# Last stage of a two-layer kernel: early small loads, a norm in two groups of tiles, two experts turned early, a tail in two groups

## The chip, the cores and the metric

The kernel runs on one core of a Trainium2 chip. The metric is the device time of one execution in microseconds (us); the median of several executions counts. Engines: TensorE (PE; PEld is its load of the stationary operand), VectorE (DVE), ScalarE (ACT), GpSimd (POOL) and SyncE (SP), which issues the DMA transfers. Each engine works its own instructions in order, and semaphores tie them together.

## The reference, cut to what matters

Two layers over x (16 x 56 tokens, width 128, so 896 tokens in 7 tiles of 128) with a context of 16 x 1500 rows. Each layer is a cross-attention and an expert layer. The change concerns the last projection of the second attention and everything after it:

```python
# end of the second attention: heads joined, 1024 -> 128; x is the residual
x = x + attn_out @ Wout
h = layernorm(x)                      # then the expert layer on h
logits = h @ gate_w.T + expert_bias   # 8 experts
weights = softmax(logits); top 2 kept and divided by their sum + 1e-6
for e in range(8):
    hid = gelu(h @ w_up[e].T)         # 128 -> 512
    out = out + gate[e] * (hid @ w_down[e].T)   # 512 -> 128
result = layernorm(out) + h + x
```

## The kernel before, in words

`build` runs the phases one behind the other, each a block in which every engine has its own list of instructions; a block begins when all engines have ended the one before. The last two are `phase_attention1` (the second attention, 16 batches: two written out, twelve in a loop, two written out) and `phase_ffn1`, the last stage.

In `phase_attention1` SyncE issues the first context load (L1085) and then, batch by batch, waits for GpSimd's signal `y_ready` and issues the next (L1088). The attention's last work is that of batch 15: two groups of output products (L1378), a division on VectorE (L1192, L1193), four transposes (L1386) and ScalarE's copy into AT1 (L1271).

In `phase_ffn1` SyncE first issues the small loads: the gate matrix gw, its bias eb and four pieces of Wout (L1525 to L1530), all counted in `small_in`, then all of the 8 experts' `up` (L1532) and `down` (L1533), 2 MB each, counted in `w_in`. TensorE waits for the small loads, transposes gw (L1652), and does the output projection of the seven token tiles (L1666, 8 products each, two pieces each in the trace). VectorE adds each to x_nat (L1558). Then comes `layer_norm` over all seven tiles: statistics (L225), aggregates (L228), epsilon (L230), ScalarE's root (L1619), reciprocal (L232), normalising into h_nat (L234).

While that runs TensorE turns expert 0's weights (`weights(0)`: four transposes of up at L1657, four of down at L1661), which ScalarE and VectorE copy out (L1617, L1552, L1555). The normed rows are transposed in two groups of tiles, 0 to 3 and 4 to 6 (L1675). Three copies of them are made: h_hi on ScalarE (L1625), the whole value hT (L1567) and the remainder h_lo (L1568) on VectorE. The router's product (L1681) works on hT, the experts' hidden products on h_hi and h_lo: each value is held as a high and a low part, so each product is three (L1708 to L1710).

The expert loop: in round e TensorE turns expert e+1's weights, does expert e's 8 hidden pieces (4 chunks by 2 halves of the tokens, 24 products, each followed by a gelu on ScalarE, L1635) and the output products of expert e-1 (L1693, 56 in the trace), which VectorE takes into acc with the gate as factor (L1602, L1604). VectorE computes the gates (top 2 and softmax, L1573 to L1588) ahead of its rounds; ScalarE does the exponential (L1627) ahead of its first gelu.

At the end VectorE adds h_nat to x_nat (L1608), norms acc over seven tiles, adds x_nat (L1610), and one store writes 448 KB (L1535).

All PSUM traffic of the stage goes through a `Ring` of eight banks: the list `names` gives each piece its place, place k uses bank k mod 8, `full` says that TensorE filled it, `free` that its reader is done. TensorE waits at `claim` for the piece eight places earlier to be free.

Of the kernel before, what the change touches and what calls it, by code (L numbers as in the profile page):

```python
# [5 lines left out]
F32 = mybir.dt.float32  # L6
# [142 lines left out]
def build(nc, A, out):  # L149
# [4 lines left out]
    with ExitStack() as outer:  # L154
# [61 lines left out]
        with ExitStack() as l1:  # L216
            AT1 = tensor(l1, "AT1", [128, NJ, NTOK])
            phase_attention1(nc, A, sem, sems, ps, locals(), ctx_rows)
            phase_ffn1(nc, A, sem, sems, ps, locals(), out_tok)
# [27 lines left out]
def transposed_tiles(h):  # L247
    return range(0, 4) if h == 0 else range(4, TT)

# [741 lines left out]
def phase_attention1(nc, A, sem, sems, ps, T, ctx_rows):  # L991
# [9 lines left out]
    with ExitStack() as st:  # L1001
# [80 lines left out]
        with nc.Block() as block:  # L1082
            @block.sync
            def _(sp):
                sp.dma_start(ctx[:], ctx_rows[0]).then_inc(ctx_in, 16)  # L1085
                with sp.Fori(1, B) as b:
                    sp.wait_ge(y_ready, b)
                    sp.dma_start(ctx[:], ctx_rows[b]).then_inc(ctx_in, 16)  # L1088
# [389 lines left out]
def phase_ffn1(nc, A, sem, sems, ps, T, out_tok):  # L1478
# [4 lines left out]
    with ExitStack() as st:  # L1483
        def sb(name, shape, dt=F32):
            return st.enter_context(nc.sbuf_tensor(name, shape, dt))
        wout = sb("g_wout", [128, NJ, D])
        gw = sb("g_gw", [E1, D])
        gwT = sb("g_gwT", [128, E1])
        eb = sb("g_eb", [128, E1])
# [16 lines left out]
        w_in, small_in, out_done = sem("g_w_in"), sem("g_small_in"), sem("g_out_done")  # L1506
        var_ready, root_done, own, norm_ready, exp_ready, exp_done, result_ready = (
            sem("g_" + n) for n in "var_ready root_done own norm_ready exp_ready exp_done result_ready".split())
        up_hi_ready, h_hi_ready = sem("g_up_hi_ready"), sem("g_h_hi_ready")
        full, free = sems("g_full", 8), sems("g_free", 8)  # L1510
        names = [("gT",)] + [("o", t) for t in range(TT)] + [("upT", 0), ("downT", 0)] \
            + [("T", h) for h in range(2)] + [("lg",)]
        for e in range(E1 + 1):
# [4 lines left out]
            if e:  # L1518
                names += [("y", e - 1, h) for h in range(2)]
        ring = Ring(list(range(8)), names, full, free)  # L1520

        with nc.Block() as block:
            @block.sync
            def _(sp):
                sp.dma_start(gw[:], A["L1_ffn_gate_w"]).then_inc(small_in, 16)  # L1525
                sp.dma_start(eb[:], A["L1_ffn_expert_bias"].rearrange("(a n) -> a n", a=1).broadcast_to((128, E1))).then_inc(small_in, 16)
                wout_rows = A["L1_xattn_Wout"].rearrange("(j r a d) n -> r a d j n", r=2, a=2, d=HD1)
                for r in range(2):
                    for a in range(2):
                        sp.dma_start(wout[HD1 * r:HD1 * (r + 1)].rearrange("d (j a) n -> d a j n", a=2)[:, a],  # L1530
                                     wout_rows[r, a]).then_inc(small_in, 16)
                sp.dma_start(up[:], A["L1_ffn_w_up"].rearrange("e (k p) d -> p e k d", p=128)).then_inc(w_in, 16)  # L1532
                sp.dma_start(down[:], A["L1_ffn_w_down"].rearrange("e p i -> p e i")).then_inc(w_in, 16)  # L1533
                sp.wait_ge(result_ready, 1)
                sp.dma_start(out_tok, acc[:]).then_inc(out_done, 16)  # L1535
                sp.wait_ge(out_done, 16)

            @block.vector
            def _(v):
# [16 lines left out]
                for t in range(TT):  # L1556
                    bank, fr, u = take(("o", t))
                    nc.vector.tensor_tensor(x_nat[:, t, :], x_nat[:, t, :], ps[:, bank, 0:D], ALU.add).then_inc(fr, 1)  # L1558
                v.wait_ge(fr, u + 1)
                layer_norm(v, chain, var_ready, root_done, 1, x_nat, h_nat, T["stats"], T["mv"], T["rstd"])  # L1560
                v.sem_inc(norm_ready, 1)
                weights(0)
                for h in range(2):
                    bank, fr, u = take(("T", h))
                    n = 128 * len(transposed_tiles(h))
                    v.wait_ge(h_hi_ready, h + 1)
                    nc.vector.tensor_copy(hT[:, 512 * h:512 * h + n], ps[:, bank, 0:n])  # L1567
                    nc.vector.tensor_tensor(h_lo[:, 512 * h:512 * h + n], ps[:, bank, 0:n],  # L1568
                                            h_hi[:, 512 * h:512 * h + n].bitcast(F32), ALU.subtract).then_inc(fr, 1)
# [21 lines left out]
                for e in range(E1 + 1):  # L1591
                    if e + 1 < E1:
                        weights(e + 1)
                    if e == 0:
                        continue
# [12 lines left out]
                chain.link(nc.vector.tensor_tensor(x_nat[:], x_nat[:], h_nat[:], ALU.add))  # L1608
                layer_norm(v, chain, var_ready, root_done, 2, acc, acc, T["stats"], T["mv"], T["rstd"])
                nc.vector.tensor_tensor(acc[:], acc[:], x_nat[:], ALU.add).then_inc(result_ready, 1)  # L1610

            @block.scalar
            def _(act):
# [4 lines left out]
                act.wait_ge(var_ready, 1)  # L1618
                nc.scalar.activation(T["rstd"][:], T["rstd"][:], ACT.Sqrt).then_inc(root_done, 1)  # L1619
                weights(0)  # L1620
                for h in range(2):
                    bank, fu, fr, u = ring(("T", h))
                    act.wait_ge(fu, u + 1)
                    n = 128 * len(transposed_tiles(h))
                    nc.scalar.activation(h_hi[:, 512 * h:512 * h + n], ps[:, bank, 0:n], ACT.Copy).then_inc(h_hi_ready, 1)  # L1625
                act.wait_ge(exp_ready, 1)
                nc.scalar.activation(lg[:], lg[:], ACT.Exp).then_inc(exp_done, 1)  # L1627
                for e in range(E1):
                    if e + 1 < E1:
                        weights(e + 1)  # L1630
                    for k in range(KI):
                        for h in range(2):
                            bank, fu, fr, u = ring(("h", e, k, h))
                            act.wait_ge(fu, u + 1)
                            nc.scalar.activation(H[e % 2][:, k, h * HALF:(h + 1) * HALF], ps[:, bank, 0:HALF],  # L1635
                                                 ACT.Gelu).then_inc(fr, 1)
                act.wait_ge(var_ready, 2)
                nc.scalar.activation(T["rstd"][:], T["rstd"][:], ACT.Sqrt).then_inc(root_done, 1)

            @block.tensor  # L1640
            def _(pe):
# [21 lines left out]
                for t in range(TT):  # L1663
# [5 lines left out]
                pe.wait_ge(w_in, 32)  # L1669
                weights(0)  # L1670
                pe.wait_ge(norm_ready, 1)
                for h in range(2):
                    bank, fu = claim(("T", h))
                    for k, t in enumerate(transposed_tiles(h)):
                        last = nc.tensor.transpose(ps[:, bank, 128 * k:128 * (k + 1)], h_nat[:, t, :], ident)  # L1675
                    last.then_inc(fu, 1)
                for h in range(2):
                    copied(("T", h))
                bank, fu = claim(("lg",))
                for t in range(TT):  # L1680
                    last = nc.tensor.matmul(ps[:, bank, E1 * t:E1 * (t + 1)], hT[:, 128 * t:128 * (t + 1)], gwT[:],  # L1681
                                            start=True, stop=True)
                last.then_inc(fu, 1)

# [13 lines left out]
                for e in range(E1):  # L1698
# [4 lines left out]
                    for k in range(KI):  # L1703
                        for h in range(2):
                            bank, fu = claim(("h", e, k, h))
                            chunk, tok = slice(128 * k, 128 * (k + 1)), slice(h * HALF, (h + 1) * HALF)
                            o = ps[:, bank, 0:HALF]
                            nc.tensor.matmul(o, up_hi[e % 2][:, chunk], h_hi[:, tok], start=True, stop=False)  # L1708
                            nc.tensor.matmul(o, up_hi[e % 2][:, chunk], h_lo[:, tok], start=False, stop=False)  # L1709
                            nc.tensor.matmul(o, up_lo[e % 2][:, chunk], h_hi[:, tok], start=False, stop=True).then_inc(fu, 1)  # L1710
                    if e:
                        outputs(e - 1)
# [43 lines left out]
```

## Time and profile before

| | us |
|---|---|
| median of 3 runs | 1502.07 (1501.69 to 1505.23) |
| the profiled execution, its own time | 1505.35 |
| its span, first to last instruction | 1503.2 |
| TensorE busy in the span | 1403.3 (93%) |
| VectorE, ScalarE, GpSimd busy | 990.8, 872.5, 331.8 |
| mean granted TensorE clock | 0.961 of full |

The profile is of one execution. Times in it are us from the start of the span. A row of the instructions in order of time gives start, duration, engine, line, operation, output and inputs, and in brackets how long the engine was idle before and what it waited for. The granted clock is 1.00 at 2.4 GHz and 0.50 at 1.2 GHz.

### The profile page before, as it was taken

Reading aid. Unit: us, or ns where it says so; the run is one execution under the profiler, and the core shown is the slowest. Engines: PE = TensorE matmul, PEld = TensorE weight load, DVE = VectorE, ACT = ScalarE, POOL = GpSimd, SP = SyncE. Lnnn points to the kernel's source line nnn. Section 1 sums busy time; section 2 is a strip of 40 time slices with the busy share of each in tenths; the row PEclk is TensorE's granted clock in tenths of the full one; section 3 lists DMA queues with packets and bytes.
Section 4 is the critical chain, followed back from the end, with each engine's and each line's share of the span. In section 5 each row is a group of like instructions: output and inputs, shape, how many; then the busy total and the mean of one; then the engine's idle time right before and its main releaser. Section 6 shows DMA issues by size and latency. Waiting matters only on the chain. (4 is left out here: it accounts for less than half of the span.)

```text
span 1503.2 us, 27825 instructions
## 1 busy us (share of the span) xinstructions
PE 1403.3 (93%) x9571; PEld 1105.7 (74%) x9571; DVE 990.8 (66%) x2199; ACT 872.5 (58%) x1276; POOL 331.8 (22%) x395
## 2 busy tenths in 40 slices
PE   4799999999999777799999999999999999996996
PEld 2477777777777544478888888888888888885996
DVE  4877777777775374577776777767777667732323
ACT  2466666666656215367667667677677676661442
POOL 4111111111110102523234342244232343000000
PEclk8999999999999798599999999999999999998898
DMA  3553543543532100100000000000000000004000
GB/s 91 121 127 83 131 115 82 133 112 84 135 88 62 42 1 21 41 13 10 22 22 21 20 2 18 20 20 20 18 3 20 20 20 1 1 1 126 1 1 13
DMA packets 24023, 70.83 MB, mean 47 GB/s; under 512 B 7288, under 2 KB 11520, under 8 KB 23840
## 3 DMA queue, kind: packets, MB, share of 16 engines
q1 hardware_dynamic: 23968, 70.09, 17.9%
q8 instruction: 35, 0.57, 0.1%
q14 instruction: 20, 0.16, 0.0%
HBM read 32.75 MB, written 0.46 MB: 22 GB/s over the span
## 5 line engine op out<-in xcount | busy, mean ns | idle before, releaser
L1202 DVE TENSOR_TENSOR b_P_lo<-ps,b_P_hi 125x896 fp32r<-125x896 f32 x192 | 208.7, 1087 | 87.8 <-ACT ps L1288 86.0
L1287 ACT ACTIVATE b_P_hi<-ps 125x896 fp32r<-125x896 f32 x192 | 176.0, 916 | 153.6 <-PE ps L1433 153.4
L1160 DVE TENSOR_REDUCE b_mx<-ps 128x1 f32<-128x500 f32 x336 | 216.4, 672 | 32.7 <-PE ps L1339 31.4
L512 DVE TENSOR_REDUCE a_mx<-ps 128x1 f32<-128x500 f32 x336 | 208.5, 673 | 41.0 <-PE ps L651 40.8
L605 ACT ACTIVATE a_P<-ps 125x896 f32<-125x896 f32 x192 | 169.6, 916 | 70.3 <-PE ps L705 34.8
L1288 ACT ACTIVATE ps<-ps 125x896 f32<-125x896 f32 x192 | 175.3, 913 | 0.0
L1423 PE MATMUL ps<-b_Q_hi,b_yT_hi 128*125 128x448 f32 x384 | 165.8, 432 | 1.1 <-DVE b_P_lo L1202 0.6
L1397 PE MATMUL ps<-b_P_hi,b_y_hi 125*128 125x448 f32 x384 | 164.6, 429 | 0.8 <-DVE b_P_lo L1202 0.8
L684 PE MATMUL ps<-a_P,a_vals 125*64 125x224 f32 x1536 | 159.4, 357 | 0.0
L1116 POOL TENSOR_SCALAR b_y<-b_ctx,b_c_mv 125x128 f32<-125x128 f32 x192 | 150.0, 796 | 7.4 <-POOL b_c_mv L1107 7.4
L1432 PE MATMUL ps<-b_Q_lo,b_yT_hi 128*125 128x448 f32 x384 | 141.1, 367 | 0.0
L1433 PE MATMUL ps<-b_Q_hi,b_yT_lo 128*125 128x448 f32 x384 | 140.8, 367 | 0.0
L1398 PE MATMUL ps<-b_P_lo,b_y_hi 125*128 125x448 f32 x384 | 140.7, 366 | 0.0
L684 PEld LDWEIGHTS ps<-a_P,a_vals 125*64 125x64 f32 x1536 | 104.6, 137 | 48.2 <-issue 17.0
L1399 PE MATMUL ps<-b_P_hi,b_y_lo 125*128 125x448 f32 x384 | 139.8, 364 | 0.0
L705 PE MATMUL ps<-a_q_rows,a_k_parts 97*125 97x224 f32 x768 | 134.6, 306 | 2.0 <-ACT a_P L605 1.8
L651 PE MATMUL ps<-a_k_bf,a_q_bf 128*128 128x500 bf16 x336 | 113.7, 384 | 9.0 <-DVE a_mx L512 5.4
L1339 PE MATMUL ps<-b_yT_bf,b_Q_bf 128*128 128x500 bf16 x336 | 117.8, 395 | 3.5 <-DVE b_yT_lo L1155 2.0
L705 PEld LDWEIGHTS ps<-a_q_rows,a_k_parts 97*125 97x125 f32 x768 | 107.5, 190 | 8.6 <-ACT a_P L605 3.1
L467 POOL TENSOR_TENSOR a_q_bf<-cst,qT 128x896 bf16<-128x896 f32 x16 | 27.1, 1693 | 334.4 <-DVE a_negm L515 334.4
L1100 POOL COPY h_nat<-AT 64x448 f32 (+1 forms) x32 | 17.8, 557 | 343.9 <-DVE b_Q_lo L1150 262.5
L1397 PEld LDWEIGHTS ps<-b_P_hi,b_y_hi 125*128 125x128 f32 x384 | 72.9, 190 | 12.8 <-issue 1.5
(246 smaller groups left out, 2433.6 us busy)
## 6 DMA issues: line engine op xcount, KB each, us to landing
a_k_parts<-a_k_hi SPq DMA_DIRECT2D x128, 187.5 KB, 4.0
a_ctx<-in_ctx_dram SPq DMA_DIRECT2D x16, 750.0 KB
a_k_parts<-a_k_lo SPq DMA_DIRECT2D x64, 187.5 KB, 3.8
b_ctx<-in_ctx_dram SPq DMA_DIRECT2D x16, 750.0 KB
g_down<-in_L_ffn_w_down_dram SPq DMA_DIRECT2D x1, 2048.0 KB, 15.9
wkv_raw<-in_L_xattn_Wkv_dram SPq DMA_DIRECT2D x1, 1024.0 KB, 5.2
f_w<-in_L_ffn_routed_w_dram SPq DMA_DIRECT2D x2, 256.0 KB, 4.1
wq_raw<-in_L_xattn_Wq_dram SPq DMA_DIRECT2D x1, 512.0 KB, 6.0
```

The source lines that it names most:

```text
L512: nc.vector.tensor_reduce(mx[:, name[2], c:c + 1], ps[:, bank, 0:CH], AX.X, ALU.max).then_inc(free, 1)
L605: nc.scalar.activation(P[t % PB0][:].rearrange("p (a g) c -> p a (g c)", a=2), scores, ACT.Exp, scale=SCALE).then_inc(exp_done[t % 2], 1)
L684: last = nc.tensor.matmul(ps[GROUP * a:GROUP * (a + 1), 4, GQ * h:GQ * (h + 1)], vals[s][:, t, g, :], P[t % PB0][:, g, :], start=(t == 0 a ...
L705: last = nc.tensor.matmul(ps[0:KP, 2 * (t % 2) + g // 2, (g % 2) * GQ:(g % 2 + 1) * GQ], k_parts[s][:, g, KP * t:KP * (t + 1)], q_rows[s][ ...
L1116: last = nc.gpsimd.tensor_scalar(y[:, t, :], ctx[:, t, :], c_mv[:, t, 0:1], c_mv[:, t, 1:2], ALU.subtract, ALU.mult)
L1160: nc.vector.tensor_reduce(mx[:, c, j:j + 1], ps[:, bank, 0:CH], AX.X, ALU.max).then_inc(fr, 1)
L1202: nc.vector.tensor_tensor(P_lo[what % PB][:], ps[0:KP, 2 * k:2 * k + 2, 0:HALF], P_hi[what % PB][:].bitcast(F32), ALU.subtract).then_inc(l ...
L1287: nc.scalar.activation(P_hi[t % PB][:], ps[0:KP, 2 * k:2 * k + 2, 0:HALF], ACT.Exp, scale=SCALE)
L1288: nc.scalar.activation(ps[0:KP, 2 * k:2 * k + 2, 0:HALF], ps[0:KP, 2 * k:2 * k + 2, 0:HALF], ACT.Exp, scale=SCALE).then_inc(exp_done[k], 1)
L1397: nc.tensor.matmul(o, y_hi[s][:, t, :], P_hi[t % PB][:, h, :], start=(t == 0), stop=False)
L1423: nc.tensor.matmul(o, hi, Q_hi[s][i][:, cols], start=True, stop=False)
L1432: nc.tensor.matmul(o, hi, Q_lo[s][i][:, cols], start=False, stop=False)
```

## The change

Five things, all in or for the last stage.

1. **Small loads.** gw, eb and the four pieces of Wout are held from before the second attention on, and SyncE issues them there, behind the first context load. The last stage's SyncE list starts with the weights, in two parts: experts 0 and 1 of up and of down (`first_in`), then experts 2 to 7 (`w_in`).
2. **Norm in two groups.** VectorE adds, measures and norms tiles 0 to 3 as soon as they are there, and tiles 4 to 6 in a second round. `norm_ready` is counted twice, ScalarE takes the root twice. h_lo gets a semaphore of its own (`h_lo_ready`), and the whole value hT is copied after it.
3. **Order on TensorE.** Projections of tiles 0 to 5, turn of expert 0, projection of tile 6, transposes of group 0, turn of expert 1, expert 0's four hidden pieces of the first half, transposes of group 1, router, expert 0's four hidden pieces of the second half; then the loop from expert 1. `names` follows this order. ScalarE does all eight gelus of expert 0 ahead of the exponential.
4. **x_nat + h_nat** goes from VectorE's tail to GpSimd, right after the norm.
5. **Tail in two groups.** The last norm's statistics and aggregates of a group follow its last accumulations, and normalising, adding and storing are done for tiles 0 to 3 and then for tiles 4 to 6.

Core of the diff:

```diff
@@ phase_attention1, SyncE @@
                 sp.dma_start(ctx[:], ctx_rows[0]).then_inc(ctx_in, 16)
+                small_in, wout = T["g_small_in"], T["wout"]
+                sp.dma_start(T["gw"][:], A["L1_ffn_gate_w"]).then_inc(small_in, 16)
+                ...
+                        sp.dma_start(wout[...], wout_rows[r, a]).then_inc(small_in, 16)
                 with sp.Fori(1, B) as b:
@@ phase_ffn1, SyncE @@
-                sp.dma_start(up[:], ...).then_inc(w_in, 16)
-                sp.dma_start(down[:], ...).then_inc(w_in, 16)
-                sp.wait_ge(result_ready, 1)
-                sp.dma_start(out_tok, acc[:]).then_inc(out_done, 16)
+                for arrived, e in ((first_in, slice(0, 2)), (w_in, slice(2, E1))):
+                    sp.dma_start(up[:, e], up_rows[:, e]).then_inc(arrived, 16)
+                    sp.dma_start(down[:, e], down_rows[:, e]).then_inc(arrived, 16)
+                for h in range(2):
+                    t = transposed_tiles(h)
+                    sp.wait_ge(result_ready, h + 1)
+                    sp.dma_start(out_tok[:, t.start:t.stop], acc[:, t.start:t.stop]).then_inc(out_done, 16)
+            @block.gpsimd
+                pool.wait_ge(norm_ready, 2)
+                nc.gpsimd.tensor_tensor(x_nat[:], x_nat[:], h_nat[:], ALU.add).then_inc(x_ready, 1)
@@ VectorE, front @@
-                for t in range(TT): ... x_nat += ps
-                layer_norm(v, chain, ..., 1, x_nat, h_nat, ...)
-                weights(0)
-                for h in range(2): hT copy, h_lo
+                residual(transposed_tiles(0))      # add and statistics, tile by tile
+                moments(0, x_nat)                  # aggregates, epsilon
+                normalise(0, 1, x_nat, h_nat).then_inc(norm_ready, 1)
+                residual(range(4, TT - 1))
+                weights(0)
+                residual(range(TT - 1, TT))
+                moments(1, x_nat)
+                low_part(0)                        # h_lo of group 0
+                normalise(1, 2, x_nat, h_nat).then_inc(norm_ready, 1)
+                full_part(0)                       # hT of group 0
+                weights(1)
+                low_part(1)
+                full_part(1)
@@ ScalarE, front @@
+                root(0, 1); weights(0); high_part(0); root(1, 2); weights(1); high_part(1)
+                for h in range(2):
+                    for k in range(KI):
+                        gelu(0, k, h)
                 act.wait_ge(exp_ready, 1)
@@ TensorE, front @@
+                for t in range(TT - 1):
+                    output_projection(t)
+                pe.wait_ge(first_in, 32)
+                weights(0)
+                output_projection(TT - 1)
+                transpose(0)
+                weights(1)
+                copied(("upT", 0))
+                pe.wait_ge(h_lo_ready, 1)
+                for k in range(KI):
+                    hidden(0, k, 0)
+                transpose(1)
+                router: tiles 0 to 3 after copied(("T", 0)), 4 to 6 after copied(("T", 1))
+                pe.wait_ge(h_lo_ready, 2)
+                for k in range(KI):
+                    hidden(0, k, 1)
+                pe.wait_ge(w_in, 32)
+                for e in range(1, E1): ...
@@ VectorE, tail @@
+                        if e == E1: bn_stats of the group's tiles of acc; moments(h, acc)
-                chain.link(nc.vector.tensor_tensor(x_nat[:], x_nat[:], h_nat[:], ALU.add))
-                layer_norm(v, chain, ..., 2, acc, acc, ...)
-                nc.vector.tensor_tensor(acc[:], acc[:], x_nat[:], ALU.add).then_inc(result_ready, 1)
+                v.wait_ge(x_ready, 1)
+                for h in range(2):
+                    chain.link(normalise(h, 3 + h, acc, acc))
+                    nc.vector.tensor_tensor(acc[:, cols], acc[:, cols], x_nat[:, cols], ALU.add).then_inc(result_ready, 1)
```

## Rows read from the trace of the kernel before

**Rows 1.** Stretches: us, busy time and count by engine, granted clock, DMA share, GB/s.

```profile
1359.38:1362.00 2.62, 0.00 (x1) 0.00 (x0) 0.00 (x0) 1.83 (x2) 0.00 (x0) 0.99 0.02 2
1362.00:1372.20 10.20, 6.24 (x29) 6.22 (x30) 0.46 (x2) 0.00 (x0) 0.00 (x0) 0.50 0.84 237
1372.20:1386.00 13.80, 10.47 (x94) 10.23 (x93) 5.20 (x27) 0.69 (x2) 0.00 (x0) 0.99 0.48 168
1386.00:1399.50 13.50, 10.15 (x39) 9.39 (x40) 8.74 (x45) 4.46 (x7) 0.00 (x0) 0.50 0.01 2
1402.54:1414.52 11.98, 11.98 (x90) 11.63 (x89) 2.41 (x6) 5.43 (x11) 0.00 (x0) 1.00 0.00 0
1491.93:1503.20 11.27, 0.00 (x0) 0.00 (x0) 7.34 (x28) 0.21 (x1) 0.00 (x0) 0.64 0.14 41
```

**Rows 2.** Instructions in order of time, start of the last stage.

```profile
1359.42 0.55 ACT L1271 ACTIVATE AT<-ps 128x448 f32<-128x448 f32 x1 [4.14 <-PE ps L1386]
...
1360.23 1.28 ACT L1619 ACT_TABLE_LOAD   x1 [0.27 <-PEq L1082]
...
1364.10 0.77 SPq L1532 DMA_DIRECT2D g_up<-in_L_ffn_w_up_dram  x1
...
1365.96 0.27 PE L1652 MATMUL ps<-cst,g_gw 8*128 8x8 f32 x1 [6.58 <-DMA g_wout<-in_L_xattn_Wout_dram]
...
1366.16 15.64 PE L1666 MATMUL ps<-g_wout,AT 128*128 128x128 f32 x112
...
1374.69 0.29 DVE L1558 TENSOR_TENSOR x_nat<-x_nat,ps 128x128 f32<-128x128 f32 x1 [1.50 <-PE ps L1666]
...
1382.16 1.45 DVE L225 BATCH_NORM_STATS2 stats<-x_nat 128x6 f32<-128x128 f32 x7
1383.64 0.58 DVE L228 BATCH_NORM_AGGREGATE mv<-stats 128x2 f32<-128x6 f32 x7
...
1384.94 1.89 DVE L234 TENSOR_SCALAR h_nat<-x_nat,mv,rstd 128x128 f32<-128x128 f32 x7
...
1388.09 1.13 ACT L1625 ACTIVATE g_h_hi<-ps 128x512 fp32r<-128x512 f32 x2 [2.94 <-PE ps L1675]
1388.79 0.69 DVE L1567 COPY hT<-ps 128x512 f32<-128x512 f32 x1 [0.45 <-ACT g_h_hi L1625]
...
1391.11 3.13 PE L1681 MATMUL ps<-g_gwT,hT 128*128 128x8 f32 x14 [2.41 <-issue]
...
1397.38 0.25 ACT L1627 ACTIVATE g_lg<-g_lg 128x56 f32<-128x56 f32 x1 [6.86 <-DVEq L1578]
```

**Rows 3.** Instructions in order of time, the end.

```profile
1491.97 0.87 DVE L1604 SCALAR_TENSOR_TENSOR g_acc<-ps,g_gate,g_acc 128x128 f32<-128x128 f32 x3 [1.56 <-PE ps L1693]
...
1498.70 1.09 DVE L1610 TENSOR_TENSOR g_acc<-g_acc,x_nat 128x896 f32<-128x896 f32 x1
1499.82 0.40 SPq L1535 DMA_DIRECT2D out_dram<-g_acc  x1
```

**Rows 4.** Chain that ended last, in order of time: start, us, what.

```profile
1408.27 6.25 PE ps L1693 x56
```

**Rows 5.** DMA issues: engine, operation, count, KB each, us to landing.

```profile
g_down<-in_L_ffn_w_down_dram SPq DMA_DIRECT2D x1, 2048.0 KB, 15.9
...
out_dram<-g_acc SPq DMA_DIRECT2D x1, 448.0 KB, 3.0
...
g_up<-in_L_ffn_w_up_dram SPq DMA_DIRECT2D x1, 0.5 KB, 9.9
```

**Rows 6.** GpSimd's groups by line: busy us, mean ns, idle before.

```profile
L1130 POOL TENSOR_TENSOR b_y_lo<-b_y,b_y_hi 125x1536 fp32r<-125x1536 f32 x16 | 56.0, 3498 | 3.0 <-POOL b_y_hi L1127 3.0
```

**Rows 7.** Stretches with a change of the clock, earlier in the kernel.

```profile
41.00:44.40 3.40, 3.34 (x10) 1.73 (x10) 2.42 (x6) 0.49 (x1) 0.00 (x0) 0.50 0.28 56
502.00:505.20 3.20, 0.91 (x5) 0.54 (x5) 1.16 (x6) 0.70 (x2) 0.00 (x0) 1.00 0.00 0
505.30:525.70 20.40, 14.03 (x53) 11.90 (x54) 12.15 (x65) 2.77 (x3) 4.06 (x15) 0.50 0.23 77
```

More of the change, by code:

```diff
@@ L248, in transposed_tiles, with row_range @@
     return range(0, 4) if h == 0 else range(4, TT)
+def row_range(h):
+    return slice(128 * transposed_tiles(h).start, 128 * transposed_tiles(h).stop)
 def phase_queries(nc, A, sem, sems, ps, T):
@@ L1517, in phase_ffn1 @@
                 names += [("h", e, k, h) for k in range(KI) for h in range(2)]
-            if e:
-                names += [("y", e - 1, h) for h in range(2)]
+            names += [("y", e - 1, h) for h in range(2)]
         ring = Ring(list(range(8)), names, full, free)
@@ L1555, in weights @@
                     nc.vector.tensor_copy(downT[e % 3][:], ps[:, bank, :]).then_inc(fr, 1)
[L1556 to L1561, printed above, removed]
-                weights(0)
@@ L1563, in _ @@
[L1563 to L1569, printed above, removed]
+                stats, mv, rstd = T["stats"], T["mv"], T["rstd"]
@@ new lines, in moments, with normalise @@
+                def moments(h, src):
+                    tiles = transposed_tiles(h)
+                    for t in tiles:
+                        last = v.bn_aggr(mv[:, t, :], stats[:, t, :])
+                    chain.link(last)
+                    cols = slice(tiles.start, tiles.stop)
+                    v.tensor_scalar(rstd[:, cols], mv[:, cols, 1], LN_EPS, None, ALU.add).then_inc(var_ready, 1)
+                def normalise(h, n, src, dst):
+                    tiles = transposed_tiles(h)
+                    cols = slice(tiles.start, tiles.stop)
+                    v.wait_ge(root_done, n)
+                    chain.link(v.reciprocal(rstd[:, cols], rstd[:, cols]))
+                    for t in tiles:
+                        last = v.tensor_scalar(dst[:, t, :], src[:, t, :], mv[:, t, 0:1], rstd[:, t:t + 1],
+                                               ALU.subtract, ALU.mult)
+                    return last
@@ new lines, in residual, with low_part @@
+                def residual(tiles):
+                    for t in tiles:
+                        bank, fr, u = take(("o", t))
+                        nc.vector.tensor_tensor(x_nat[:, t, :], x_nat[:, t, :], ps[:, bank, 0:D], ALU.add).then_inc(fr, 1)
+                        v.wait_ge(fr, u + 1)
+                        last = v.bn_stats(stats[:, t, :], x_nat[:, t, :])
+                    chain.link(last)
+                def low_part(h):
+                    bank, fr, u = take(("T", h))
+                    cols, n = row_range(h), 128 * len(transposed_tiles(h))
+                    v.wait_ge(h_hi_ready, h + 1)
+                    nc.vector.tensor_tensor(h_lo[:, cols], ps[:, bank, 0:n], h_hi[:, cols].bitcast(F32),
+                                            ALU.subtract).then_inc(h_lo_ready, 1)
@@ new lines, in full_part @@
+                def full_part(h):
+                    bank, fr, u = take(("T", h))
+                    nc.vector.tensor_copy(hT[:, row_range(h)], ps[:, bank, 0:128 * len(transposed_tiles(h))]).then_inc(fr, 1)
+                residual(transposed_tiles(0))
+                moments(0, x_nat)
+                normalise(0, 1, x_nat, h_nat).then_inc(norm_ready, 1)
+                residual(range(4, TT - 1))
+                weights(0)
+                residual(range(TT - 1, TT))
+                moments(1, x_nat)
@@ L1606, in _ @@
                         v.wait_ge(fr, u + 1)
-                chain.link(nc.vector.tensor_tensor(x_nat[:], x_nat[:], h_nat[:], ALU.add))
-                layer_norm(v, chain, var_ready, root_done, 2, acc, acc, T["stats"], T["mv"], T["rstd"])
-                nc.vector.tensor_tensor(acc[:], acc[:], x_nat[:], ALU.add).then_inc(result_ready, 1)
+                        if e == E1:
+                            for t in transposed_tiles(h):
+                                last = v.bn_stats(stats[:, t, :], acc[:, t, :])
+                            chain.link(last)
+                            moments(h, acc)
+                v.wait_ge(x_ready, 1)
+                for h in range(2):
+                    tiles = transposed_tiles(h)
+                    cols = slice(tiles.start, tiles.stop)
+                    chain.link(normalise(h, 3 + h, acc, acc))
+                    nc.vector.tensor_tensor(acc[:, cols], acc[:, cols], x_nat[:, cols], ALU.add).then_inc(result_ready, 1)
             @block.scalar
@@ L1632, in _ @@
                         for h in range(2):
[L1633 to L1638, printed above, removed]
+                            gelu(e, k, h)
+                for h in range(2):
+                    root(h, 3 + h)
             @block.tensor
@@ L1662, in weights, with output_projection @@
                     last.then_inc(fu, 1)
-                for t in range(TT):
+                def output_projection(t):
                     bank, fu = claim(("o", t))
@@ L1668, in _, with transpose @@
                     last.then_inc(fu, 1)
[L1669 to L1672, printed above, removed]
+                def transpose(h):
                     bank, fu = claim(("T", h))
+                    pe.wait_ge(norm_ready, h + 1)
                     for k, t in enumerate(transposed_tiles(h)):
@@ L1696, in outputs @@
                         last.then_inc(fu, 1)
-                for e in range(E1):
+                pe.wait_ge(w_in, 32)
+                for e in range(1, E1):
                     if e + 1 < E1:
@@ L1704, in _ @@
                         for h in range(2):
[L1705 to L1712, printed above, removed]
+                            hidden(e, k, h)
+                    outputs(e - 1)
                 outputs(E1 - 1)
```

81 lines of the change are left out of this document (53 added, 28 removed).

## Prediction

> **What bounds the kernel now.** I read the mean busy time by stretch first, then the instructions in order of time from the end of the second attention to the end, then the chain of waits. In the expert loop TensorE has no pause at all: 11.98 us busy of 11.98, at the full clock [rows 1]. The change doesn't touch that loop from the second expert on, so its time can only come from the two ends of the stage.
>
> At the front end, the last ScalarE copy of the attention starts at 1359.42 and takes 0.55; the new stage begins 0.26 later with a table load of 1.28 (1360.23) [rows 2]. TensorE's first instruction there comes at 1365.96, after the small loads, and the projections start at 1366.16. The clock had fallen to half (1.2 GHz) at 1362.0 and came back at 1372.2 [rows 1]. The projections end at 1381.8, the norm of all seven tiles then runs alone on VectorE until 1386.83, and the clock falls again at 1386.0 and is back at 1399.5 [rows 1, 2]. At the back end TensorE stops at 1491.93 and 11.27 us of VectorE and one store follow [rows 1, 3].
>
> **Base of the sum.** The profiled execution took 1505.35 us, its span 1503.2; the median of the three runs is 1502.07. I sum a saving in the span and take it off the median. So the same forecast for a profiled execution as slow as this one would stand 3.3 higher.
>
> **Front end, at the full clock.** I lay out the new order from S, the first TensorE instruction. The six small loads are issued at the start of the second attention, so nothing is awaited. SyncE issues them between the first context load and its loop, whose next issue waits for y_ready: they stand behind a load and ahead of an idle queue, 0 there; as a bound, once the 5.7 us that they took here. S is about 0.3 after the last ScalarE copy (the table load's own 0.27): S = 1360.3 instead of 1365.96. The pause of TensorE before S is then about 1 us instead of 6.6.
>
> TensorE's work up to the end of expert 0's hidden products: the transpose of the gate matrix 0.27; seven projections at 1.79 each, the distance of two of VectorE's adds at full clock (0.29 busy + 1.50 idle) [rows 2], 12.5; two experts' turns, 0.44 + 0.44 each (four transposes, at 0.112 like the 128-column pieces of the output products, 6.25 for 56 [rows 4]), 1.76; seven transposes of the norm, 0.78; fourteen router pieces, 3.13 at half clock [rows 2], 1.57 at full; 24 hidden products in 11.98 - 0.88 - 6.25 = 4.85. Sum 21.7.
>
> Its waits. The fourth projection ends at S+7.4. VectorE's add 0.29 and a statistic 0.21 (1.45 for seven), four aggregates of 0.083 (0.58 for seven), 0.7 for the epsilon step, ScalarE's root and the reciprocal (what lies between the aggregates' end at 1384.22 and 1384.94) and four normalisings of 0.27 (1.89 for seven) [rows 2] with small gaps put norm_ready 1 at S+10.3; TensorE wants it after the seventh projection, at S+13.7: hidden. The last group: add 6 at S+14.2, aggregates and epsilon by S+14.8, then VectorE stands in low_part(0), which ends at S+15.6, because ScalarE's high part (1.13 for two) follows the transposes at S+14.1. TensorE, ready at S+15.0, waits 0.6 for it. Normalising is done at S+16.6, before the four hidden products end at S+18.1. The router then waits for full_part(1), which stands behind full_part(0), weights(1) and low_part(1) on VectorE (0.69 for 512 columns [rows 2], so 0.69, twice 0.69, and some 0.55 for each of the 384-column ones): S+20.1 against TensorE's S+19.3, 0.8. So waits of 1.4, and hidden products of expert 0 end at S+23.1 to 23.3 = 1383.6. Before they end at 1402.54 [rows 1]: 18.9 saved.
>
> In the old terms: 5.7 for the loads, 3.1 for projections at full clock, the pauses 4.3 (norm) and 2.4 (copies) for 1.4, and some 5 for turns, router and hidden products run at half clock.
>
> Next, ScalarE. It now has the gelus ahead of the exponential: one table load of 1.28 before the first gelu, eight of some 0.5 (5.43 for 11 instructions in an expert [rows 1]), a load, the exponential, the copy of the third expert's weights, a load. VectorE offers the exponential 3.1 us after the router's end, as here (1394.24 to 1397.38 [rows 2]), at S+23.9, but ScalarE is through with gelus and load only at about S+25.1. Eight dependent small steps at some 0.24 (the 0.7 above by three) put the gates at S+27.3. VectorE takes weights(2) only behind the gates, and the bank that it frees is wanted by the seventh hidden product of expert 1 at S+27.9, while it comes free at about S+28.1: 0.3 lost. Bounds 0 and 2.6 (two table loads fully exposed). Front end: 18.9 - 0.3 = 18.6.
>
> The first two experts' weights, 1 MB, are issued at S instead of the old fifth and sixth place. The old 4 MB needed from 1364.10 to 1380.8 (issue of up 0.77 [rows 2], then 15.9 to the landing of down [rows 5]), 16.7; a quarter of it lands at about S+6, and TensorE wants it at S+11.0. The rest lands by S+17, wanted at S+23.3. Both hidden.
>
> GpSimd's add of x_nat and h_nat: 3498 ns for 1536 columns [rows 6], so 2.0 us for 896, from S+16.6. VectorE's steps beside it all read PSUM, and the sum is wanted 100 us later: 0, bound 2.0.
>
> **Back end.** The first group's last accumulations end 2.7 us ahead of TensorE's end E (the second group's 24 pieces), so its statistics and aggregates are done by E. For the second: three accumulations 0.87 (they stay), three statistics 0.62, aggregates 0.25, epsilon and root 0.4 to E+2.3, reciprocal 0.2, four normalisings 1.08, add 0.65 (1.09 for 896 columns [rows 3], by 512), reciprocal 0.2, three normalisings 0.81, add 0.47, with gaps: E+5.65. Before: E+7.89 (1499.82), so 2.2. The full x_nat add (1.1) is part of it. The store was 448 KB, landing 3.0 after issue [rows 5]; 192 KB are left at the end. At the 290 GB/s of that transfer this saves 0.9; bounds 0 and 1.7. The first store is issued 1.6 before the second and has moved its 256 KB by then. Back end: 3.1.
>
> **Sum:** 18.6 + 3.1 = 21.7 at full clock throughout, 1480.4 on the median.
>
> **The clock.** Rows show falls in two kinds of places: 2.6 us after the last product with nothing since [rows 1], and at 505.3 after 3.2 us in which TensorE was busy 0.91 [rows 7]. That last one is the other attention's end, the twin of S: there TensorE had a short pause before its new work and the clock still fell. The new front has two thin places. One is S (busy 0.63 in the 2.6 us before, then dense). The other is the router: products of 8 columns over 2.4 us with a pause of 0.8, and the old trace stays at half clock from the router at 1391.11 [rows 2], through the transposes behind it, until 1399.5. I take one lapse as likeliest, most probably at the router. Its price: the nearest short one stood 3.4 us at half clock, 41.00 to 44.40 [rows 7], so half of it is lost, 1.7. Bounds 0 and 7.0 (the longest: 20.4 us at half clock, 14.03 busy [rows 7], half of that). Forecast: 21.7 - 1.7 = 20.0, so 1482.1.
>
> **Rivals.**
> 1. No lapse: 1480.4. For it: both thin places are short. Against: the fall at 505.3. 0.27.
> 2. A long lapse: falling at S or at the router and standing through transposes and router, as 505.30 to 525.70 stood. Price 7.0: 1487.4. For it: 1391.11 to 1396.0 without a pause and without a rise. Against: dense projections bring the clock back in 6.2 us (1366.0 to 1372.2). 0.15.
> The old trace runs router and transposes without a pause from 1391.11 to about 1396 at half clock [rows 1, 2]. By the Trainium skill (TensorE: Matmul & The Clock Gate, Part 4: PE-mode transpose) transposes don't count as busy in the way products do. By that rule the time would be this rival's, 1487.4, against 1482.1 by the nearest short lapse; the trace agrees for that stretch, but no row tells transposes from the router's products.
> 3. The weights come late: if the four loads share the DMA engines evenly, the first two land with the last, at 1360.3 + 16.7 = 1377.0 against S+11.0 = 1371.3: 5.7, so 1486.1. Against: up landed after 9.9 and down after 15.9, one after the other [rows 5]. 0.06.
> 4. Slower: the clock stays down in the expert loop. At half clock an expert's 11.98 would be at most doubled, 12 us lost for each [rows 1]. From two experts on it eats the 21.7; with three, 1480.4 + 36 = 1516. Against: the loop stands at 1.00 [rows 1]. 0.02.
> 5. The front is another wait's: the loads weren't what held TensorE, or code loading takes their place, and only the back end and part of the norm come: 1495. 0.03. No measurable change: 0.01.
>
> **The numbers.** The forecast has 0.46: one short lapse, 1482.1. Rivals 1 to 3 add 0.48. Range 1478.5 to 1488.0: from no lapse less 1.9 for gaps mis-sized, to the long lapse with 0.6 above. 0.3% (4.5 us) is about what a measurement can tell from no change; faster 0.96, same 0.02, slower 0.02.
>
> **What would show it.** TensorE's first instruction within 0.5 us of the stage's start, the seven projections in 12.5 us; the start of expert 2's loop (the turn of expert 3) near 1396 to 1398 instead of 1414.52; the granted clock between, and how long it stands at half; waits for h_lo_ready and for the copy of the second group near 0.6 and 0.8; from TensorE's end to the second store's issue 5.7 us, to the end 8.2. The prediction is wrong if the granted clock is down for over 8 us, if TensorE waits for the weights, or if the loop itself is not 12.0 us per expert.

## The result and the profile after

| | before | after |
|---|---|---|
| median, us | 1503.65 (1501.69 to 1506.94, 4 runs) | 1483.07 (1481.58 to 1487.95, 4 runs) |
| ratio to before, 95% interval | | 0.9868 [0.9843, 0.9892] |
| profiled execution, its span | 1505.35, 1503.2 | 1487.95, 1486.1 |
| ScalarE's last copy of the attention ends at | 1359.97 | 1362.22 |
| from there to the end of the span | 143.2 | 123.9 |
| TensorE's end to the end of the span | 11.3 | 8.2 |

The change makes the kernel 20.6 us faster in the median, and 20.0 was forecast. The four runs of the changed kernel lie up to 6.4 us apart, so the agreement to 0.6 says less than it seems. The row of ScalarE's copy matters for all that follows: the part of the kernel that the change doesn't touch ends 2.3 us later in the profile after, so spans can't be compared, but the stretch from that copy to the end can. It is 19.4 us shorter in this profile, which holds one piece at half clock ahead of TensorE's end, and 20.9 shorter in two more profiles of the same kernel, which hold none.

Stretches of the changed kernel (us, busy time and count of PE, PEld, DVE, ACT, POOL, granted clock, DMA share, GB/s), to be held against [rows 1]:

```profile
1361.64:1363.35 1.71, 0.82 (x8) 0.83 (x8) 0.17 (x1) 1.40 (x2) 0.00 (x0) 0.98 0.00 0
1363.35:1366.71 3.36, 3.36 (x18) 3.36 (x17) 0.58 (x2) 0.42 (x1) 0.00 (x0) 0.50 0.85 249
1366.71:1387.98 21.27, 19.70 (x156) 18.95 (x155) 13.80 (x63) 7.07 (x14) 2.13 (x1) 1.00 0.50 160
1387.98:1400.53 12.55, 12.24 (x90) 11.47 (x89) 4.50 (x17) 7.44 (x13) 0.00 (x0) 1.00 0.00 0
1400.53:1412.52 11.99, 11.99 (x91) 11.63 (x89) 3.28 (x9) 4.95 (x9) 0.00 (x0) 1.00 0.01 2
1477.87:1486.10 8.23, 0.00 (x1) 0.00 (x0) 5.47 (x22) 0.41 (x2) 0.00 (x0) 0.80 0.18 56
```

The half clock of the front end has shrunk from 10.2 and 13.5 us [rows 1] to one piece of 3.36 us. An expert takes 11.99 us as before. Expert 1's round, the first of the loop, takes 12.55.

The start of the stage, instructions in order of time, against [rows 2]:

```profile
1361.68 0.54 ACT L1288 ACTIVATE AT<-ps 128x448 f32<-128x448 f32 x1 [4.14 <-PE ps L1403]
...
1362.49 1.28 ACT L1687 ACT_TABLE_LOAD   x1 [0.27 <-PEq L1090]
...
1362.53 0.20 PE L1732 MATMUL ps<-cst,g_gw 8*128 8x8 f32 x1 [0.89 <-PEq L1090]
...
1366.24 0.29 DVE L1602 BATCH_NORM_STATS2 stats<-x_nat 128x6 f32<-128x128 f32 x1
...
1375.10 0.60 PE L1737 MATMUL ps<-cst,g_up 128*128 128x128 f32 x4
...
1379.89 0.44 PE L1761 MATMUL ps<-g_h_hi,g_up_hi 128*128 128x448 f32 x1 [0.66 <-issue]
...
1380.68 0.68 DVE L1614 COPY hT<-ps 128x512 f32<-128x512 f32 x1
...
1380.85 2.13 POOL L1555 TENSOR_TENSOR x_nat<-x_nat,h_nat 128x896 f32<-128x896 f32 x1 [97.43 <-DVE h_nat L1593]
...
1384.60 0.83 PE L1780 MATMUL ps<-g_gwT,hT 128*128 128x8 f32 x6 [0.91 <-DVE hT L1614]
...
1388.56 1.28 ACT L1710 ACT_TABLE_LOAD   x1
...
1390.14 0.21 DVE L1642 TENSOR_REDUCE g_gsum<-g_lg 128x7 f32<-128x56 f32 x1 [1.64 <-ACT g_lg L1710]
```

TensorE starts 0.31 us after ScalarE's copy. The turn of expert 0 (1375.10) follows the projections without waiting for weights; the first hidden product comes after a pause of 0.66, for h_lo, which VectorE ends at 1379.79; the router's second part waits 0.91 for hT. GpSimd's add takes 2.13 and stands beside VectorE copies of 0.68, as long as elsewhere. VectorE waits 1.64 for the exponential, since ScalarE loads its table only when the gelus are done.

The end, against [rows 3]:

```profile
1477.91 0.87 DVE L1662 SCALAR_TENSOR_TENSOR g_acc<-ps,g_gate,g_acc 128x128 f32<-128x128 f32 x3
...
1481.32 0.69 DVE L1675 TENSOR_TENSOR g_acc<-g_acc,x_nat 128x512 f32<-128x512 f32 x1
...
1482.04 1.95 SPq L1549 DMA_DIRECT2D out_dram<-g_acc  x2
...
1483.03 0.56 DVE L1675 TENSOR_TENSOR g_acc<-g_acc,x_nat 128x384 f32<-128x384 f32 x1
```

### The profile page after: what moved, and what is told of

Same layout as the page of the kernel before. It is cut to its first block and busy times, and to the rows that moved or that the text cites. A ratio compares the mean times of both kernels' runs of the same rounds, so it can differ in the third digit from the quotient of the medians.

```text
span 1486.1 us, 27837 instructions
## 1 busy us (share of the span) xinstructions
PE 1400.0 (94%) x9571; PEld 1101.6 (74%) x9571; DVE 990.9 (67%) x2203; ACT 873.4 (59%) x1279; POOL 332.9 (22%) x396
```

## The experiments

One measure serves for all the kernels: the stretch from the end of ScalarE's last copy of the attention to the end of the span, in each kernel's own profile, "the stage" below. It is needed because the place of that copy varies from 1356.31 to 1362.22 over the 14 profiles of this case, while the instructions ahead of it are the same but for the early loads' issue and, in three of them, ten added products. The second attention itself, from TensorE's first product to that copy's end, takes 781.7 to 782.4 us in each; what varies lies ahead of it. The kernel before was timed anew beside each group of runs, and its median lay between 1502.30 and 1503.65; differences of medians are taken within a group. "Lapse": a piece at half clock that begins within 5 us of TensorE's first instruction of the stage. The last column goes up to TensorE's end.

| kernel | median, us | ratio to before, 95% interval | stage, us | half clock in the stage |
|---|---|---|---|---|
| before | | | 143.2 | 10.2 and 13.5 |
| changed | 1483.07 | 0.9868 [0.9843, 0.9892] | 123.9 | lapse of 3.4 |
| change_again | 1483.26 | 0.9876 [0.9843, 0.9908] | 122.3 | none |
| change_third | 1481.33, one run | | 122.3 | none |
| loads_only | 1495.44 | 0.9953 [0.9935, 0.9971] | 136.1 | lapse of 3.4, then 13.6 |
| loads_late | 1494.09 | 0.9936 [0.9910, 0.9961] | 130.2 | 10.2, from before the start |
| tail_only | 1500.50 | 0.9982 [0.9965, 0.9999] | 140.0 | as before |
| keep_clock | 1483.25 | 0.9866 [0.9843, 0.9888] | 122.4 | none |
| turn2_early | 1484.12 | 0.9881 [0.9860, 0.9903] | 121.6 | none |
| both | 1483.31 | 0.9875 [0.9853, 0.9898] | 121.8 | none |
| both_short (the same kernel again) | 1483.54 | 0.9870 [0.9834, 0.9906] | 121.9 | none |
| router_pause | 1486.57, one run | | 126.2 | 3.5 behind the router |
| weights_whole | 1489.35 | 0.9908 [0.9885, 0.9931] | 132.2 | lapse of 3.4, then 3.4 and 6.8 |
| add_on_vector | 1482.64, one run | | 123.4 | none |

### The parts one by one

**loads_only.**

```diff
 # kernel before; phase_attention1, SyncE, behind the first context load
+    gw, eb, four pieces of wout  -> g_small_in
 # phase_ffn1, SyncE
-    gw, eb, four pieces of wout  -> small_in
```

> The kernel before with the first part alone: the six small loads issued behind the first context load of the second attention; weights, norm, order and tail as before. Theory of the sum: TensorE starts about 0.3 us after ScalarE's last copy, 5.7 earlier; its seven projections take 12.5 us at full clock, or 14.2 with one lapse of 3.4 us, instead of 15.6; the weights land some 17 us after the stage's start, so the first turn waits up to 3 us, hidden behind the norm; the pauses of the norm and the half clock behind it stay. 7 to 9 us faster than before, about 1496. Rival (the weights' landing sets the front instead): under 5 us faster. Second rival (the early loads cost the attention something): the second attention, 781.6 us from TensorE's first product to ScalarE's last copy, is longer by what is lost.

The stage is 7.2 us shorter with a lapse, the median 6.9 (ratio 0.9953). TensorE starts 0.32 after the copy, the projections end 14.5 us later, the pauses and the 13.6 us at half clock of the norm stay. So the start gives 5.7 and the higher clock in the projections 1.3 (15.8 us from TensorE's first instruction to their end before, 14.5 here). The attention takes 781.7, against 782.2: the early loads cost it nothing.

**loads_late.**

```diff
 # changed kernel; phase_attention1, SyncE
-    gw, eb, four pieces of wout
 # phase_ffn1, SyncE, ahead of up and down
+    gw, eb, four pieces of wout
```

> The changed kernel with the first part undone: the six small loads at the head of the last stage's SyncE list again, all else as changed. Theory of the sum: TensorE starts 5.7 us later, the clock falls in the long pause and the projections take 15.6 instead of 14.2: 7 us slower than the changed kernel, about 13.5 faster than before. The new order itself must keep the clock up from there on, through the router. Rival (the parts aren't additive, since the norm in groups needs early projections): slower than the changed kernel by more than 9. Rival of the prediction's text (the router is a thin place): half clock again after the router.

The stage is 130.2, 6.3 longer than the changed one's with a lapse and 7.9 longer than without: as expected, and 13.0 shorter than before. The median's gain, 8.2 us, is less than the 13.5 expected (the interval reaches from 5.9 to 13.5): three of its five runs lie at 1494.1 to 1494.3 and two at 1489.5 to 1489.9. The profiled one is of the lower pair; the upper three have no profile. A step of this size arises in other executions at some 35 us (see the last section), but that it was at work here is not shown. Once up, the clock stays up through the router.

**tail_only.**

```diff
 # kernel before; the tail and the store of the changed one
-    x_nat += h_nat on VectorE; layer_norm over 7 tiles; add; one store
+    x_nat += h_nat on GpSimd after the norm; statistics and moments per group;
+    normalise, add, store per group
```

> The kernel before with the tail of the changed one: x_nat + h_nat on GpSimd after the norm, last statistics, normalising, add and store in two groups. Theory of the sum: from TensorE's end to the end of the span 8.2 us instead of 11.3, 3.1 faster than before, nothing else moves; about the bound of what the timing can tell. Rival (GpSimd's add of 2 us holds up VectorE's copies ahead of the router): less than 2 faster, with copies of hT and h_lo longer than 0.69 us.

From TensorE's end to the end of the span it takes 8.2 us, as expected. The stage is 3.2 shorter. The median gains 1.8 (0.9982, interval just below 1), so the timing alone hardly shows this part.

Added up, 7.2 for the loads, 3.2 for the tail and 9.8 for norm and order (loads_late's stage against tail_only's, both with the loads late) are 20.2; measured together 19.4 in an execution with a lapse and 20.9 in two without. The loads' 7.2 come from an execution with a lapse, so 20.2 is to be held against 19.4: 0.8 is shared, and otherwise each part gives its own. The 9.8 stand for the norm in groups, the order on TensorE and the split weights together; no run takes the norm and the order apart.

**add_on_vector.**

```diff
 # changed kernel
-    gpsimd: wait norm_ready 2; x_nat += h_nat -> x_ready
-    v.wait_ge(x_ready, 1)
+    chain.link(nc.vector.tensor_tensor(x_nat[:], x_nat[:], h_nat[:], ALU.add))
```

> The changed kernel with x_nat + h_nat back on VectorE's tail, behind the statistics of the second group. Theory: the 1.1 us of the add stand on the tail's chain again: 9.35 us from TensorE's end to the end of the span instead of 8.2, and nothing changes at the front, so GpSimd's add costs nothing there. Rival (GpSimd's add slows VectorE's copies at the front): the router and expert 0 come up to 1 us earlier than at 18.57 and 29.98 after the first instruction.

The tail is 9.3, 1.1 longer; the router and the first output products start 18.57 and 29.98 us after TensorE's first instruction with and without GpSimd's add. It costs nothing there. The kernel was timed once, so this rests on its profile.

**weights_whole.**

```diff
-                for arrived, e in ((first_in, slice(0, 2)), (w_in, slice(2, E1))):
+                for arrived, e in ((first_in, slice(0, E1)),):
```

> The changed kernel with the weights in one piece each: all of up, then all of down, and TensorE's first turn waits for both. Theory (the split is what brings experts 0 and 1 in time): both land some 17 us after the start of the stage where TensorE wants them at 11.0, so TensorE stands 6 us before the first turn with the seventh projection behind it, and in a pause as long as the router's of 3.3 us the clock falls as well, 1.7 us or more: the stage 7 to 9 us longer than 122.3. Rival (the DMA engines are quicker, or the projections' lapse covers it): under 3 longer.

The stage is 9.9 longer than 122.3, more than the 7 to 9 expected, and 8.3 longer than the changed one's with a lapse; this execution had one too. TensorE waited 3.9 itself (rather than 6, since the lapse had made the projections 1.6 late and the weights landed at 16.6, not 17), and the clock did the rest: it fell 1.3 us after TensorE had resumed, for 3.4 us, and again at the router, for 6.8. The profiled run is the slowest of six, and the medians say less: 13.2 us below the kernel before, where the changed one is 20.6 below. The instruction that waited, and the stretches about the router:

```profile
1378.83 0.66 PE L1737 MATMUL ps<-cst,g_up 128*128 128x128 f32 x4 [3.89 <-DMA g_down<-in_L_ffn_w_down_dram]
```

```profile
1388.14:1390.33 2.19, 1.28 (x13) 1.19 (x11) 1.02 (x2) 1.96 (x3) 0.25 (x1) 1.00 0.00 0
1390.33:1397.16 6.83, 6.83 (x24) 6.20 (x24) 2.81 (x27) 4.53 (x9) 0.00 (x0) 0.50 0.02 4
1397.16:1402.00 4.84, 4.84 (x26) 4.50 (x26) 2.94 (x10) 4.80 (x10) 0.00 (x0) 1.00 0.00 0
```

### The clock

**change_again and change_third.**

> The changed kernel again, for another execution's clock. Theory (the one lapse lies where TensorE's work is thin around the stage's start and depends on the execution): 1480 to 1484 us, the seven projections between 12.5 and 14.3 us after the start, full clock through the router. Rival (the router is the thin place, the profiled execution was lucky): half clock at some time within 6 us after the router.

> The changed kernel a third time. Theory: from ScalarE's last copy to the end of the span either 122.3 us (no lapse) or up to 1.7 more (one lapse around the start), and no half clock after the router. Rival: another value, from something that varies besides the clock.

Both had no lapse and the same 122.3. So in three profiles the changed kernel's stage spreads by 1.6 us, and the lapse accounts for it.

**keep_clock.**

```diff
                 for n in fin:
+                    if n in (("out", 0), ("oT", 0)):
+                        keep(3)      # bf16 products of 448 columns into a free bank
                     finish(B - 1, 1, n)
+                keep(4)
```

> The changed kernel with ten idle-time products on TensorE (bf16, 448 columns, written to a bank that nothing reads) in its pauses at the very end of the second attention: three before the last output products, three before the last transposes, four behind them. Theory (a thin stretch of TensorE's work around the stage's start is what lets the clock fall): full clock from the attention's end on, the projections 13.8 us after the start as in the execution without a lapse, from ScalarE's last copy to the end of the span 122.3 us in every execution, instead of 122.3 or 123.9 by chance; in the median 0 to 1.6 us faster than the changed kernel. Rival (the fall doesn't hang on this stretch): a stretch at half clock after the stage's start all the same. Second rival: the products delay the attention's last copy, by up to 0.2 each.

No lapse in its profile, nor in the two of `both` below, but the last four products make TensorE's start 0.17 later. Without such products three of eight executions with early loads had a lapse, and those are the three whose attention ended latest (1361.7 to 1362.2, against 1356.3 to 1358.5); the three with them ended at 1357.0, 1360.4 and 1360.8. So the place in time may be what decides. The three with the lapse had also all had a long copy at some 35 us, and the five without it had not (see the last section); of the three with the added products two had had it. Three executions don't show that the products prevent anything. The median shows no gain, and what decides about the lapse stays open.

**router_pause.**

```diff
                 low_part(1)
+                4 copies of 384 columns, PSUM to acc, each linked to the next
                 full_part(1)
```

> The changed kernel with four more copies on VectorE (0.55 each) ahead of the copy that the router's second part waits for, so that TensorE's pause in the router grows from 0.9 to some 3.2 us. Theory (the router is near a limit, as the prediction's text had it): half clock after it, 1.7 us lost or more beside the 2.3 of the pause. Rival (a pause of this length between dense products doesn't bring the clock down): full clock, the stage 2.3 us longer and nothing else.

The pause grew by 2.4 us and the stage by 3.9, so the clock took 1.5, somewhat less than expected: it fell 0.9 us after TensorE had resumed (1381.63) and stood at half for 3.4 us. The kernel was timed once. Stretches, the first from the router's first product:

```profile
1377.40:1382.45 5.05, 1.77 (x17) 1.68 (x16) 3.25 (x6) 3.63 (x6) 0.23 (x1) 1.00 0.00 0
1382.45:1385.95 3.50, 3.50 (x11) 3.10 (x11) 2.81 (x27) 1.17 (x3) 0.00 (x0) 0.51 0.03 7
1385.95:1388.00 2.05, 2.05 (x15) 1.91 (x15) 0.00 (x0) 1.84 (x3) 0.00 (x0) 1.00 0.00 0
```

In weights_whole the clock fell at 1390.33, behind the ordinary pause of 0.91. So there is one fall in ten executions with the pause of 0.91, and one in one with 3.3. This agrees with the router being near a limit and doesn't prove it: the one in ten is also the only one whose clock had come back so shortly before the router (at 1383.51, 4.6 us ahead of 1388.14).

### The stall in the loop's first round

**turn2_early.**

```diff
 # VectorE
                 v.sem_inc(exp_ready, 1)
+                weights(2)
                 v.wait_ge(exp_done, 1)
 # ScalarE
+                weights(2)
                 act.wait_ge(exp_ready, 1)
 # the loops skip weights(2) in round 1
```

> The changed kernel with expert 2's weights copied out by ScalarE and VectorE ahead of the exponential, into the time in which VectorE waits for it. Theory (TensorE's stall of about 0.7 us in expert 1's hidden products hangs on the bank that VectorE frees only behind the gates): the stall is gone, from the first TensorE instruction of the stage to its end 0.7 us less than in the changed kernel at the same clock (113.7 without a lapse, so 113.0); the gates come 0.6 later and nobody waits for them. Rival (the stall is that of ScalarE's gelus behind two table loads): unchanged or longer.

From TensorE's first instruction to its end 113.13 instead of 113.73, and the round is without a pause: the stall of 0.6 hung on the bank behind the gates.

```profile
1383.27 0.69 DVE L1571 TENSOR_TENSOR g_up_lo<-ps,g_up_hi 128x512 fp32r<-128x512 f32 x1 [0.64 <-ACT g_up_hi L1683]
...
1384.48 0.25 ACT L1712 ACTIVATE g_lg<-g_lg 128x56 f32<-128x56 f32 x1
```

```profile
1380.00:1388.00 8.00, 8.00 (x46) 7.45 (x45) 5.39 (x36) 7.88 (x15) 0.00 (x0) 1.00 0.01 3
```

The first row is the copy that frees the bank, ahead of the exponential; TensorE is busy throughout the stretch. The time of such an edit is below what the runs can tell (1484.12 against 1483.25 for keep_clock, timed beside it, intervals overlapping).

**both**, the two edits together.

> The two edits together, candidate for the best version. Theory: from ScalarE's last copy of the attention to the end of the span 121.6 us (122.3 - 0.7), at full clock throughout; median 1481 to 1482, 1 to 2 under the changed kernel's, inside what the timing can tell. Rival: the two aren't additive, 122.3 or more.

> The kernel with both edits again, for another execution's clock. Theory: no lapse, 121.6 to 121.8 us from ScalarE's last copy to the end of the span. Rival (no lapse so far was chance; without these products two of five executions had one): a stretch at half clock within 4 us after the start.

Stage 121.8 and 121.9, the shortest but for turn2_early alone, which lacks the 0.17 of the late start. The expected median of 1481 to 1482 did not come: no version is told from the changed kernel in the medians (1483.3 and 1483.5 against 1483.1 and 1483.3). By the profile turn2_early is the best; by its median, 1484.1, it is not.

## Why the prediction was right

S is TensorE's first instruction of the stage and E its end, as in the prediction. The values at full clock are those of change_again.

**Start.** S comes 0.31 after ScalarE's copy, 0.3 forecast. The loads were what held TensorE: with them early, and nothing else changed (loads_only), it starts after 0.32. The early issue cost the attention nothing.

**Projections.** Without a lapse the last one ends 13.77 us after S, forecast 13.7; with the lapse 15.4.

**Waits.** For h_lo 0.66, forecast 0.6; for hT 0.91, forecast 0.8. The router ends at S+21.3, forecast 20.8. A statistic standing alone takes 0.29, not a seventh of 1.45: in the row of seven [rows 2] they overlap. It was mis-sized by 0.08 per tile and cost little, as six of the seven lie beside projections.

**The stall behind the gates.** Its mechanism was right, shown by turn2_early; 0.3 forecast, 0.6 measured. ScalarE is through with gelus and table load at S+25.7, 0.6 later than forecast, and so the gates are done at S+27.9 instead of 27.3, while TensorE wants the bank only 0.3 later.

**Sum of the front.** TensorE's first output products were due at S+29.3 at full clock and start at S+29.98. So the front saves 0.7 less than the 18.6 forecast at full clock: 0.3 in the stall and 0.4 spread over the steps ahead of it.

**Weights.** TensorE doesn't wait for them. In the profile after, the first two experts' land at S+5.6 (forecast 6) and the rest at S+16.4 (forecast 17). Whole, they land too late and TensorE waits 3.9 (weights_whole).

**Tail.** From E to the end of the span 8.23, forecast 8.2.

**Clock.** This is the one step that was wrong in its text: "one lapse as likeliest, most probably at the router". Its size was right, 3.36 us at half clock against 3.4 from the nearest row, some 1.6 lost. Its place was the other thin spot, the stage's start, and there it came in three of eight executions with early loads; at the router in one of ten. So by these few profiles the likeliest case of a single execution is no lapse at all, 122.3 in the stage. That is the first rival, which had been given 0.27, and two of the changed kernel's three profiles are of it. That the forecast of 1482.1 lies within 1.2 us of the measured medians is in part luck: at full clock the stage was forecast at 121.5 (143.2 - 21.7) and is 122.3, and the 1.7 for a lapse covered those 0.8.

The prediction gave a chance to a long lapse, held through transposes. In weights_whole the clock stood at half from 1390.33 to 1397.16; hidden products ran without a pause from 1391.05 and eight transposes from 1395.68 to about 1397.2. In the same profile it came back at 1383.51, 0.7 us into twelve transposes behind projections, and stayed up through them. By the Trainium skill (TensorE: Matmul & The Clock Gate, Part 4: PE-mode transpose) transposes don't count as busy in the way products do, so that these returns would rather have come later. The two places speak against that only weakly, since dense products stood just ahead of both, and no run was made to settle it.

**The rivals.** Late weights, a lasting lapse, another wait at the start and the loop at half clock are all refuted for the changed kernel by the rows of its profiles.

## What to carry to other kernels

When a stage begins with small loads and the queue of the stage before is idle, issue them there: the saving is the wait and also the clock that the wait lets fall, here 7.2 us together in the profiles. Split a norm between two products so that its first group runs beside the last products, and then look for the engine that is next in line, here VectorE, whose order leaves TensorE pauses of 0.66 and 0.91. Measure such an edit from a fixed instruction ahead of the stage to the end: the untouched part varied by 5.9 us, more than the tail's part gave.

## What the runs showed of the hardware

- The executions of one and the same first part (everything ahead of the second attention) end up to 5.7 us apart: TensorE's first product of the second attention lies between 574.57 and 580.24. Most of it goes with one small copy of VectorE at 34 to 36 us. GpSimd then runs two memsets of 5.1 us, one behind the other. In seven profiles the copy starts 0.11 us or more before the second memset and takes 0.18 to 0.27. In the seven others it starts from 0.03 before the second memset on, and ends 0.03 to 0.04 after that memset, having taken 4.9 to 5.2 us. The first seven have TensorE's product at 574.57 to 576.48, the others at 577.77 to 580.24, in the mean 3.6 later. No run moved the memset, so the coincidence is shown in 14 of 14 and the cause is inferred; the 2 us or so within each group stay open. The copy and the second memset in the profile after, then the same in change_again:

```profile
36.00 5.15 DVE L536 COPY ctx_mv<-a_c_mv 125x24 f32<-125x24 f32 x1
36.02 5.09 POOL L492 MEMSET a_k_parts<- 1x6000 f32 x1
```

```profile
35.55 0.27 DVE L536 COPY ctx_mv<-a_c_mv 125x24 f32<-125x24 f32 x1
35.84 5.09 POOL L492 MEMSET a_k_parts<- 1x6000 f32 x1
```

- A pause of TensorE of 3.3 us between the router's two parts was followed by 3.4 us at half clock; the same pause at 0.91 was followed by nothing in nine executions and by 6.8 us at half clock in the tenth.
- With two stores of 256 and 192 KB instead of one of 448 KB the end comes 0.9 us sooner after the last add: 2.5 us from the last add's end to the end of the span (1483.59 to 1486.1) against 3.4 (1499.79 to 1503.2).
